# Product-key expert retrieval over 16 token tiles in one program, with each tile's lists made in one piece beside the up products

### Which function is being tuned?

```python
x = x + _L1_ffn_ref(_layernorm(x, axis=-1), w_q, keys, expert_down, expert_up, norm_w)
# in _L1_ffn_ref: xn is the RMS-normed input, q = xn @ w_q.T in 8 heads of two halves
sim2 = jnp.einsum('bthd,hkd->bthk', q[..., 1, :], keys[:, :, 1, :])
s1, i1 = jax.lax.top_k(sim1, K)
s2, i2 = jax.lax.top_k(sim2, K)
all_idx = (i1[..., :, None] * NKEYS + i2[..., None, :]).reshape(b, t, H, K * K)
all_sc = (s1[..., :, None] + s2[..., None, :]).reshape(b, t, H, K * K)
fs, pk = jax.lax.top_k(all_sc, K)
fi = jnp.take_along_axis(all_idx, pk, axis=-1)
wd = expert_down[fi]
wu = expert_up[fi]
hidden = jax.nn.gelu(jnp.einsum('btd,bthkd->bthk', xn, wd), approximate=False)
hidden = hidden * jax.nn.relu(fs)
return jnp.einsum('bthk,bthkd->btd', hidden, wu)
```

### What was edited?

The five blocks become one program over tiles t = -3 to 15 without barriers and without the loop. At tile t it does the rounds and up products of t, the down products and the turning of the lists of t + 1, the lists of t + 2 (in one piece, after the fourth round), and the similarities of t + 3 (in the fourth round). The norm of a batch is spread over three rounds of one tile, and buffers alternate by tile or by batch instead of being copied at a block's end. `ACT_ROUNDS` is empty, so all one-hot matrices stay on VectorE. The arithmetic of each step is the same.

```diff
         hot_part = sb("hot_part", [P, 2, CG, P], BF16)
         hot_tile = sb("hot_tile", [P, 2, CG, ET], BF16)
         hot_w = sb("hot_w", [P, 2, PARTS, CG, ET], BF16)
-        w_parts = sb("w_parts", [P, PARTS, QT, NK], BF16)
-        w_rest = sb("w_rest", [P, QT, NK])
-        xT = sb("xT", [P, KC, T])
-        xT_old = sb("xT_old", [P, KC, T])
-        turned = sb("turned", [P, ROWS, QT, NK])
-        turned_old = sb("turned_old", [P, 2, QT, NK])
-        sims = sb("sims", [P, QT, PH, 2, NK])
+        w_parts = sb("w_parts", [P, 2, PARTS, NK], BF16)
+        w_rest = sb("w_rest", [P, NK])
+        xn = sb("xn", [P, QT, D])
+        square = sb("square", [P, D])
+        xT = sb("xT", [P, 2, KC, T])
+        turned = sb("turned", [P, 2, ROWS, NK])
+        sims = sb("sims", [P, 2, PH, 2, NK])
...
+        LEAD = 3
+
+        def tiles():
+
+            for t in range(-LEAD, NT):
+                yield t, t >= 0, t + 1 if 0 <= t + 1 < NT else None, t + 2 if 0 <= t + 2 < NT else None, \
+                    t + 3 if t + 3 < NT else None
+
+        def begins(t):
+
+            return t + LEAD if t + LEAD < NT and (t + LEAD) % QT == 0 else None
+
...
+        def weight_bank(r, a):
+            return (6, 4)[r % 2] + a
+
...
         with nc.Block() as block:
             @block.tensor
             def _(pe):
+                def down_products(t, steps):
+
+                    for n in steps:
+                        m = t * NDOWN + n
+                        if m >= 2:
+                            pe.wait_ge(sem("gelu_done"), m - 1)
+                        for i in range(ED):
+                            for c in range(KC):
+                                last = pe.matmul(ps[:, 2 + n % 2, i * P:(i + 1) * P], down[:, c, ED * n + i, :],
+                                                 xT[:, (t // QT) % 2, c, (t % QT) * P:(t % QT + 1) * P],
+                                                 start=(c == 0), stop=(c == KC - 1))
+                        last.then_inc(sem("down_ready"), 1)
...
+                def outer(r):
+                    pe.wait_ge(sem("hot_w_ready"), r + 1)
+                    if r >= 2:
+                        pe.wait_ge(sem("weighted"), 2 * (r - 1))
...
+                    last.then_inc(sem("outer_ready"), 1)
+
+                def up_products(t):
+                    pe.wait_ge(sem("weighted"), 2 * RN * (t + 1))
+                    if t >= 1:
+                        pe.wait_ge(sem("x_added"), t)
+                    pe.wait_ge(sem("sims_stored"), 2 * min(t + LEAD + 1, NT))
+                    for i in range(ET):
+                        last = pe.matmul(ps[:, 1, 0:D], act_h[:, t % 2, i, :], up[:, i, :],
+                                         start=(i == 0), stop=(i == ET - 1))
+                    last.then_inc(sem("up_ready"), 1)
+
+                def turn_x(t, k):
+
+                    b = t // QT
+                    if k == 0:
+                        pe.wait_ge(sem("xn_ready"), QT * (b + 1))
+                        if t > LEAD:
+                            pe.wait_ge(sem("x_added"), t - LEAD)
+                        if t:
+                            pe.wait_ge(sem("sims_stored"), 2 * t)
+                    else:
+                        pe.wait_ge(sem("xT_ready"), KC * b + 1)
+                    for q in range(QT):
+                        last = pe.transpose(ps[:, 1, q * P:(q + 1) * P], xn[:, q, k * P:(k + 1) * P], core.ident[:, :])
+                    last.then_inc(sem("xn_turned"), 1)
+
+                def similarities(t):
+                    pe.wait_ge(sem("xT_ready"), KC * (t // QT + 1))
+                    if t >= LEAD:
+                        pe.wait_ge(sem("turned_stored"), 2 * (t - LEAD + 2) if t - LEAD + 1 < NT else 2 * NT)
+                    elif t:
+                        pe.wait_ge(sem("sims_stored"), 2 * t)
+                        pe.wait_ge(sem("turned_stored"), 2 * max(t - 1, 0))
+                    if t > LEAD:
+                        pe.wait_ge(sem("x_added"), t - LEAD)
+                    for a in range(2):
+                        for c in range(KC):
+                            last = pe.matmul(ps[:, a, :], xT[:, (t // QT) % 2, c, (t % QT) * P:(t % QT + 1) * P],
+                                             w_sim[:, c, a * BANK:(a + 1) * BANK],
+                                             start=(c == 0), stop=(c == KC - 1))
+                        last.then_inc(sem("sims_ready"), 1)
+
+                def turn_lists(t):
+                    pe.wait_ge(sem("lists_ready"), t + 1)
+                    pe.wait_ge(sem("sims_stored"), 2 * min(t + 2, NT) - 1)
+                    for i in range(ROWS):
+                        last = pe.transpose(ps[:, 0, i * P:(i + 1) * P],
+                                            twice[:, i, :, :].rearrange("p a s -> p (a s)"), core.ident[:, :])
+                    last.then_inc(sem("lists_turned"), 1)
+
                 for c in range(KC):
                     for s in range(2 * PH):
                         last = pe.matmul(ps[:, 2 * c + s // PH, (s % PH) * NK:(s % PH + 1) * NK],
                                          w_q[:, s, c * P:(c + 1) * P], keys[:, s, :], start=True, stop=True)
                         if s % PH == PH - 1:
                             last.then_inc(sem("w_sim_ready"), 1)
+                pe.wait_ge(sem("w_sim_stored"), 2 * KC)
+
+                for t, live, t1, t2, t3 in tiles():
+                    for n in range(RN):
+                        if live:
+                            outer(t * RN + n)
+                        if n == 0 and t1 is not None:
+                            turn_lists(t1)
+                        if n in (1, 2) and begins(t) is not None:
+                            turn_x(begins(t), n - 1)
+                        if n == 3 and t3 is not None:
+                            similarities(t3)
+                        if t1 is not None:
+                            down_products(t1, range(n * STEPS, (n + 1) * STEPS))
+                    if live:
...
             @block.scalar
             def _(act):
+                def gelu(t, steps):
+                    if t >= 2 and steps.start == 0:
+                        act.wait_ge(sem("up_ready"), t - 1)
+                    for n in steps:
+                        act.wait_ge(sem("down_ready"), t * NDOWN + n + 1)
+                        act.activation(act_h[:, t % 2, ED * n:ED * (n + 1), :],
+                                       ps[:, 2 + n % 2, :].rearrange("p (i t) -> p i t", i=ED), ACT.Gelu)\
+                            .then_inc(sem("gelu_done"), 1)
...
+                def store_turned(t):
+                    act.wait_ge(sem("lists_turned"), t + 1)
+                    if t >= 2:
+                        last = RN * (t - 1) - 1
+                        act.wait_ge(sem("hot_tile_ready"), last + 1)
+                        act.wait_ge(sem("hot_part_dve"), dve_rounds(last))
+                        act.wait_ge(sem("parts_ready"), t - 1)
...
+                                       ACT.Copy).then_inc(sem("turned_stored"), 1)
+                def copy_xT(t, k):
+                    b = t // QT
+                    act.wait_ge(sem("xn_turned"), KC * b + k + 1)
+                    if b >= 2:
+                        act.wait_ge(sem("down_ready"), NDOWN * QT * (b - 1))
+                    act.activation(xT[:, b % 2, k, :], ps[:, 1, :], ACT.Copy).then_inc(sem("xT_ready"), 1)
+
+                def store_sims(t):
+                    for a in range(2):
+                        act.wait_ge(sem("sims_ready"), 2 * t + a + 1)
+                        if t >= 2:
+                            act.wait_ge(sem("sims_used"), t - 1)
+                        act.activation(sims[:, t % 2, a * PH // 2:(a + 1) * PH // 2, :, :],
+                                       ps[:, a, :].rearrange("p (h a k) -> p h a k", a=2, k=NK),
+                                       ACT.Copy).then_inc(sem("sims_stored"), 1)
...
                 for i in range(2 * KC):
                     act.wait_ge(sem("w_sim_ready"), i + 1)
-                    act.activation(w_sim[:, i // 2, (i % 2) * BANK:(i % 2 + 1) * BANK], ps[:, i, :], ACT.Copy)
+                    act.activation(w_sim[:, i // 2, (i % 2) * BANK:(i % 2 + 1) * BANK], ps[:, i, :], ACT.Copy)\
+                        .then_inc(sem("w_sim_stored"), 1)
+                for t, live, t1, t2, t3 in tiles():
+                    for n in range(RN):
+                        if n == 0 and t1 is not None:
+                            store_turned(t1)
+                        if n in (1, 2) and begins(t) is not None:
+                            copy_xT(begins(t), n - 1)
+                        if n == 3 and t3 is not None:
+                            store_sims(t3)
+                        if t1 is not None:
+                            gelu(t1, range(n * STEPS, (n + 1) * STEPS))
+                        r = t * RN + n + 2
...
+            @block.gpsimd
+            def _(pool):
```

(203 more changed lines are left out.)

301 lines of the change are left out of this document (54 added, 247 removed).

### Where does the old version spend its time?

The page is one execution under the profiler, slowest core; times in us unless marked ns, Lnnn a source line. Parts: engine busy times, 40 slices in busy tenths (PEclk is TensorE's granted clock), DMA queues, the critical chain, the costliest instruction groups (busy, mean ns, idle before and its releaser), DMA issues. The chain is left out here.

```text
span 3105.7 us, 54987 instructions
## 1 busy us (share of the span) xinstructions
PE 2485.5 (80%) x21854; PEld 1931.2 (62%) x21854; DVE 1771.8 (57%) x4045; ACT 984.6 (32%) x1893; POOL 1163.4 (37%) x827
## 2 busy tenths in 40 slices
PE   4798999858873798887478889599973978879797
PEld 2566666636652677776335556366652867868696
DVE  2668777834535634332256775233238896968854
ACT  2764737313331522221145555222211102111010
POOL 0688888940000144443352330000002444544453
PEclk9999999979985899998789999799986989989898
DMA  2010101020000189998721110511000000000000
GB/s 90 28 42 14 54 2 55 1 81 34 2 15 28 43 289 307 315 323 229 236 74 35 43 42 2 223 40 64 1 1 1 2 2 2 2 2 2 2 2 28
DMA packets 100601, 214.14 MB, mean 69 GB/s; under 512 B 14708, under 2 KB 55928, under 8 KB 97912
## 3 DMA queue, kind: packets, MB, share of 16 engines
q1 hardware_dynamic: 78776, 151.95, 14.2%
q0 software_dynamic: 16528, 53.17, 6.2%
q10 hardware_dynamic: 5040, 5.47, 0.5%
HBM read 181.01 MB, written 29.53 MB: 68 GB/s over the span
## 5 line engine op out<-in xcount | busy, mean ns | idle before, releaser
L2630 POOL TENSOR_TENSOR pr_hot_w<-pr_hot_tile,pr_w_parts 128x512 bf16<-128x512 bf16 x192 | 324.5, 1715 | 260.1 <-DVE pr_hot_tile L2713 260.1
L518 POOL TENSOR_TENSOR ssm_h<-ssm_h,ssm_c_all 128x1024 f32<-128x1024 f32 x128 | 309.8, 2420 | 147.9 <-DVE ssm_h L543 147.7
L543 DVE TENSOR_TENSOR_SCAN ssm_h<-ssm_dA,ps 128x1024 f32<-128x1024 f32 x128 | 291.0, 2280 | 123.2 <-PE ps L248 89.4
L248 PEld LDWEIGHTS ps<-ssm_diag_b,ssm_uT 128*128 128x128 f32 x2048 | 258.3, 200 | 90.7 <-DVE ssm_h L543 47.8
L2177 POOL DMA_INDIRECT moe_xg<-x_rows_scratch,moe_token_row x192 | 187.6, 977 | 317.0 <-PE ps L2193 193.4
L248 PE MATMUL ps<-ssm_diag_b,ssm_uT 128*128 128x128 f32 x2048 | 263.4, 284 | 38.3 <-DVE ssm_h L543 38.3
L2501 PE MATMUL ps<-pr_xT_old,pr_down 128*128 128x128 f32 x2048 | 248.2, 282 | 26.3 <-issue 16.8
L2501 PEld LDWEIGHTS ps<-pr_xT_old,pr_down 128*128 128x128 f32 x2048 | 241.2, 197 | 34.0 <-issue 33.1
L2209 PE MATMUL ps<-moe_xgT,moe_weights 128*128 128x128 f32 x1536 | 202.2, 288 | 64.0 <-DMA moe_weights<-L_ffn_experts_dram 59.6
L2528 PE MATMUL ps<-pr_up,pr_act_h 128*128 128x256 f32 x1024 | 233.7, 391 | 9.4 <-DVE pr_act_h L2728 9.4
L2209 PEld LDWEIGHTS ps<-moe_xgT,moe_weights 128*128 128x128 f32 x1536 | 189.2, 201 | 74.2 <-issue 56.1
(11 more groups left out here) (337 smaller groups left out, 4482.7 us busy)
## 6 DMA issues: line engine op xcount, KB each, us to landing
moe_weights<-L_ffn_experts_dram SPq DMA_DIRECT2D x192, 384.0 KB, 6.0
y_rows_scratch<-moe_y SPq DMA_DIRECT2D x96, 256.0 KB, 6.5
ssm_c_all<-xdbl_scratch SPq DMA_DIRECT2D x16, 1024.0 KB, 4.7
ga_cT<-ctx_T_dram SPq DMA_DIRECT2D x4, 1601.0 KB, 6.5
ca_cT<-ctx_T_dram SPq DMA_DIRECT2D x4, 1601.0 KB
ca_cN<-ctx_dram SPq DMA_DIRECT2D x4, 1536.0 KB
sa_flipped<-rel_rows_scratch SPq DMA_DIRECT2D x1, 4096.0 KB, 16.6
pr_down<-L_ffn_down_T_dram POOLq DMA_DIRECT2D x1, 4096.0 KB, 24.5
```

Source lines behind the costliest of these rows:

```text
L248: last = pe.matmul(ps[:, HS * (s % 2) + i, q * P:(q + 1) * P], uT[:, d, q, :], diag_b[:, HS * part + i, q, :], start=True, stop=True)
L518: pool.tensor_tensor(hs, hs, c_all[:, HS * part:HS * (part + 1), :], ALU.mult)\
L543: dve.tensor_tensor_scan(h[:, s % RING_H, :, :].rearrange("p s t -> p (s t)"), dA[:, s % RING_A, :, :].rearrange("p s t -> p (s t)"), ps[: ...
L2630: last = pool.tensor_tensor(hot_w[:, r % 2, part, :, :], hot_tile[:, r % 2, :, :], w_parts[:, part, q, c * CG:(c + 1) * CG].unsqueeze(2) . ...
```

### How fast was the old version?

| | |
|---|---|
| time, median of three | 3099.84 us |
| the profiled execution: own time / span | 3107.52 / 3105.7 us |
| busy in the span: TensorE, VectorE, ScalarE, GpSimd | 80%, 57%, 32%, 37% |
| peer stage, by the timeline: first matmul (L2458) | at 2283.83 us |
| peer stage: mean granted TensorE clock from 2283 to 3103 us | 0.88 |
| peer stage: busy TensorE, VectorE in those 820 us | 652.1, 611.8 us |

### Faster or slower?

Faster: a run takes 2.9% less time than it did.

The changed kernel takes 3008.4 us (median of 4, 2998.9 to 3011.0) where the kernel before takes 3099.9 us: a ratio of 0.9705 with a 95% interval of 0.9686 to 0.9724, 91.5 us less.

A forecast was written before the change was run, and what follows sets the result against it. TensorE and VectorE, both almost full at about 38 us a tile, were to bound it; 594 us of tiles plus 100 us ahead make a 694 us stage instead of 820, saving 126: 2974 us, 2940 to 3016 in 8 cases of 10.

The forecast's parts named there:

- Main cause, as said beforehand: Block edges: the change takes away list making and down products that stand alone; stage about 694 us instead of 820.
- 8.4 us of idle: Block edge of the old kernel: TensorE idles 8.4 us after a barrier, then does 16.3 us of lone down products.
- A plain tile: Middle tile of the merged pipeline: 38.6 us of TensorE work at full clock, VectorE in step, taken as 39 us.
- VectorE's own work: VectorE in each tile: 37.9 us busy in the old block, still about 38 us after the change.
- 24 us for the three norms that land in VectorE's rounds: Norms inside the rounds: 24 us added for three of them, within the 594 us for the tiles.
- the old stage as 820 us: Whole stage before the change: taken as 820 us, 97 us of lists only, then four blocks of about 180 us.
- The twelve tiles after the first: The 12 tiles that still have similarities beside them: 39 us each.
- The last three: Last three tiles, which have less to do: 36, 35 and 31 us.
- the head up to the end of its up products: Stage start to the end of the first tile's up products: 100 us, of which two lists take 31.
- The way to a slower kernel: TensorE clock through the stage: a grant of 0.75 would give about 3,200 us; slower was given 0.03.

### Why was the prediction right in its direction and too high in its gain?

The prediction was 2974 us (2940 to 3016), a gain of 126 us; measured were 3008.4 us and 91.5 us, a ratio of 0.9705 (0.9686 to 0.9724). The range held the time near its upper end. With the waits taken out that it had left out (two small GpSimd operations of each norm moved, see below), the kernel took 2975.3 us, next to the forecast 2974; so close a hit is partly luck, as other terms of the sum missed by 7 to 9 us in both directions.

**Main cause, as said beforehand.** The kernel is faster because making the lists, and the down products of each batch's first tile, no longer stand alone. TensorE's time without work in the stage fell from 161.0 to 72.8 us. The traces' stage went from 813.2 to 714.9 us. Of these 98.3 us, 50.7 lie in the head: two tiles' lists instead of four before the first round, the first norm beside the key products, and the first down products beside list making. On the chip, 32 us of it came back (37.5 us in the trace) when the norm was put behind the key products again and two extra lists' work ahead of the first round. Another 51 us lie in the three batch periods. There 31 us came back (43 in the trace) when a barrier was put back at each of the three batch edges and the next tile's down products behind it, with nothing beside them. The two put back by themselves make 63 of the 91.5 us, the barriers' own 14.5 us among them. A batch edge was worth more than those 51 us say. In the kernel without the norms of batches 1 to 3 four tiles took 153.3 us, 35 us less than the old 188.4; the change kept 20 of these, and the norm inside the rounds took 15 back.

**Rivals for the gain.** Three barriers alone, with the order of work kept, cost only 14.5 us. The old kernel with its loop written out gained 7.3 us (14 us by the traces). The prediction did not name that loop, though half of the 8.4 us of idle that it counted at an edge is the loop's: 4.6 us stay without it.

**A plain tile: right.** Forecast were 38.6 us of TensorE work, VectorE in step with it, 39 us a tile. Measured were 38.3 us, with TensorE 99.6% busy at the granted clock of 1.00. That VectorE is nearly as long was shown when TensorE lost the down products in three tiles (busy 24.5 to 26.1 us) and they still took 36.5 to 38.1 us. VectorE's own work was put a little high: 37.9 us a tile was forecast from a block that had a norm in it, and a plain tile has 36.4.

**The step that failed: "24 us for the three norms that land in VectorE's rounds".** They cost 47.3 us by the medians, 44.8 us in the traces (31.5 in tiles 4 and 8, 13.3 in the head): without the norms of batches 1 to 3 the kernel took 2961.1 us. The prediction counted VectorE's own 8 us each and left out the order on GpSimd. In the program each of a norm's two root operations on GpSimd stands ahead of the weights of the next round, and waits for VectorE. GpSimd sat there and TensorE ran dry for 6.50 and 5.45 us. In the 6 us behind the first gap the granted clock was 0.52, close to the lower of its two levels (1.2 GHz), and a down step took 6.16 us instead of 3.73; over the whole tile the mean was 0.84. With the two roots one round later and nothing else changed, the kernel took 2975.3 us, 33 us less, and those tiles 44.3 and 44.7 us instead of 53.4 and 54.6. The norms then cost 14 us, less than the 24 of the forecast.

The Trainium skill, page "TensorE: Matmul & The Clock Gate", section "Architectural detail: the array is 16× 32×32, not 1× 128×128", has GpSimd's queue as strictly first in, first out, where TensorE's can pull weight loads ahead of matmuls. The trace agrees: in tile 4 of the changed kernel VectorE had the one-hot matrix of round 1 ready by 2502.0 us, and GpSimd built the weights from it only when the root ahead of them had run at 2509.75 us. The same page, section "What's actually happening", has TensorE's clock at half rate when idle and at full rate when busy. The trace agrees: 0.52 right behind a gap of 6.50 us, and 1.00 in the tiles without gaps.

**The other terms.** The prediction measured the old stage as 820 us, where its last sum ended 813.2 us after its start: 7 us of gain that were never there. The twelve tiles after the first were forecast at 468 us and took 459.3 us without the norms' extra, 8.7 less. The last three took 108.7 us instead of 102, and the head up to the end of its up products, without a norm's share, 102.1 instead of 100 (its terms as listed add up to 98). In the traces the sum closes: 694 + 20.8 (norms) - 8.7 + 6.7 + 2.1 = 714.9 us, which is what the stage took.

**The way to a slower kernel: not taken.** The forecast feared a granted clock of 0.75 through the stage. It was 1.00 (2.4 GHz) in the windows of plain tiles up to the 13th and 0.93 over the stage, 0.88 before: with TensorE fed with fewer gaps the clock rose, and the same matmuls kept it busy for 642.1 us instead of 652.1.

Left open: traces and medians differ by up to 12 us in what an edit costs, the more so for the kernel with barriers and down products alone behind them. Two kernels were timed in a session in which the kernel before was 5 us faster. By the ratios to the kernel before, what was put back in the head costs 36 us instead of 32, what was put back at the edges 32 instead of 31, and moving the roots gains 38 us instead of 33. No run put back the whole head and the edges together, so that the parts add up to the whole was not tried.

### What carries over to other kernels?

When blocks are merged into one pipeline, price what stood alone at each edge (here 50.7 us of head and 12 to 20 us a batch, 35 where the norm's waits are left out), not the barrier (5 us). Then walk through each engine's program in order: a small helper operation that waits for a slow producer must stand behind the urgent work of the next round, not ahead of it, even on an engine that is 39% busy. Here moving two operations a norm on GpSimd gained 33 us of a possible 125.

### What did the runs show of the hardware that was not expected?

A small GpSimd instruction took up to ten times its usual time when it ran beside VectorE's one-hot writes. In the kernel with the roots moved, a 64-column subtraction took 3.10 us where the same line usually takes 0.31 us. An ordinary one, and then the long one with VectorE's two instructions in the same time:

```profile
2506.30 0.31 POOL L2683 TENSOR_TENSOR pr_w_parts<-pr_w_rest,pr_w_parts 128x64 bf16<-128x64 f32 x1
```
```profile
2748.83 3.10 POOL L2683 TENSOR_TENSOR pr_w_parts<-pr_w_rest,pr_w_parts 128x64 bf16<-128x64 f32 x1
2748.88 0.68 DVE L2770 TENSOR_TENSOR pr_hot_tile<-pr_iota,pr_turned 128x512 bf16<-128x512 f32 x1
2749.48 2.27 DVE L2774 TENSOR_TENSOR pr_hot_part<-pr_iota,pr_turned 128x2048 bf16<-128x2048 f32 x1
```

It is no rare event. In the traces of the changed kernel and of the five kernels made from it, 47 of the 384 small GpSimd instructions that split the weights took 2.2 to 3.1 us, 7 of 64 in the changed kernel itself. Each of the 47 overlapped VectorE's write of the large one-hot matrix (2.3 us) and ended 0.09 to 0.18 us behind it; none of the others took over 0.9 us. Mostly this costs little. In this tile a weight product (1.04 us as a rule) met VectorE's next pair right behind and took 3.81 us, TensorE idled for 2.54 us, and the tile took 41.6 us, where it took 37.9 in the trace of the changed kernel. That the overlap is the cause is read from the times; no run moved the one-hot writes away. It may be part of why runs of one kernel differ by 10 us, which no run tested either.
